# A shared ring of three PSUM banks and regrouped products in a causal attention stage

## The chip, the cores and the metric

The kernel runs on one core of a Trainium2 chip. Its time is device time in microseconds (us), the median of several runs. TensorE (PE) multiplies, with its weight loads (PEld) beside it, VectorE (DVE), ScalarE (ACT) and GpSimd (POOL) do the elementwise work, and SyncE (SP) issues most DMAs. Each engine works through its own queue in order, and engines wait for one another on semaphores.

## The reference

The kernel computes one transformer block with adaptive layer norm: attention on 4 sequences of 1024 tokens with 512 features in 16 heads, then a feed-forward part with 4-bit weights.

```python
h = _layernorm(x) * (1 + ca) + sa
q, k, v = (h @ Wq), (h @ Wk), (h @ Wv)             # 16 heads of 32
scores = einsum('bthd,bshd->bhts', q, k) * tril    # masked scores are 0, not -inf
attn = softmax(scores / T ** 0.5)
x = x + ga * (einsum('bhts,bshd->bthd', attn, v) @ Wo)
x = x + gb * ffn(_layernorm(x) * (1 + cb) + sb)    # dequantised gate/up/down, silu, rms norm
```

A key behind the query counts with score 0, so every row needs its maximum, the share of the keys behind it, and the sum of exponentials to divide by.

## The kernel before

Three parts follow each other: projections and weight decoding (to about 387 us of the span), attention (387 to 1192 us), and the feed-forward part. The change lies in attention.

**Steps and blocks.** Attention runs 16 steps, `n` from 0 to 15, after a short opening (`n = -1`). A step is one sequence and four heads. Its transposed scores (keys down the partitions, queries across) are computed in 12 blocks: blocks 0 to 3 are the queries' first half of 512, with four key tiles, and blocks 4 to 11 the second half, with eight. In blocks 0 to 3 and 8 to 11 the key tile lies on the diagonal, so fewer queries count: 512, 384, 256 and 128 columns, of which TensorE computes no fewer than 256.

**What TensorE does in a block.** Four matmuls `ps_st` (L1125), one per head, each into one bank of a ring of three (`RING`); ScalarE turns each into exponentials `probsT` (L1271). Two blocks later (`LAG = 2`) come the products `ps_o` with the values (L1147) and the sums `ps_sum` with a column of ones (L1145), each of four matmuls of 32 output columns side by side, which the trace shows as eight. Between them stand the *units*: row scores `ps_s` (L174) of the **next** step, 40 a step and three or four a block, of which VectorE takes the row maxima (L187 on the diagonal, L190 elsewhere, both in `maximum`). The `ps_s` banks are two.

The order in a block is written out by hand: scores 0, unit, scores 1, products, unit, scores 2, sums, unit, scores 3, then a small product if the block has one (`MISC`), then the remaining unit.

**Small products.** Six times a step something small goes through one bank, `ps_misc`, and ScalarE reads it after the exponentials of that block: `max` (L1157), the row maxima turned, which ScalarE copies (L1230) and sends by two DMAs of its own queue into the stacked queries (L1234); `weight` (L1160), which it turns into `e0` (L1241); and `behind` (L1164), the values behind a tile, added up in four dependent operations (L1252). Each occurs once per half.

**Half ends.** When the last products of a half are done, VectorE reads `ps_o` and `ps_sum` out (`read_out`, L1297 and L1298) and at once makes the inverses of the sums (`invert`, L1306, L1308, L1310), in blocks 1 and 5, behind the maxima of these blocks. GpSimd multiplies by them (`finish`, L1082, in blocks 2 and 6), ScalarE and GpSimd split the result into a high and a low part, and SyncE stores it. The first product of the next half waits until `ps_o` is read.

**The last step** has no units. It carries the first output projections of the following part instead (`first_project`, `first_turn`), in the two `ps_s` banks.

## Time and profile before

| what | value |
|---|---|
| time, median of 3 runs | 1959.35 us (1957.12 to 1966.18) |
| time of the profiled execution, its span | 1962.62 us, 1960.9 us |
| PE busy | 1809.4 us, 92% |
| DVE busy | 1238.5 us, 63% |
| ACT busy | 898.8 us, 46% |
| POOL busy | 795.5 us, 41% |
| mean granted TensorE clock | 0.963 |
| attention, 387 to 1192 us: PE, DVE, ACT, POOL busy | 757.7, 543.6, 430.4, 279.2 us of 805 |

A row of the timeline gives start and duration in us, engine, line and operation, what it writes and reads, how many instructions are merged in it, and in brackets how long the engine was idle before it and what ended that. Durations of matmuls include their latency, so that successive ones overlap; what a matmul takes of TensorE's time is read from the distance between the starts of two. The granted clock is 1.00 at 2.4 GHz and 0.50 at 1.2 GHz.

### The profile page before, as it was taken

Reading aid. Unit: us, or ns where it says so; the run is one execution under the profiler, and the core shown is the slowest. Engines: PE = TensorE matmul, PEld = TensorE weight load, DVE = VectorE, ACT = ScalarE, POOL = GpSimd, SP = SyncE. Lnnn points to the kernel's source line nnn. Section 1 sums busy time; section 2 is a strip of 40 time slices with the busy share of each in tenths; the row PEclk is TensorE's granted clock in tenths of the full one; section 3 lists DMA queues with packets and bytes.
Section 4 is the critical chain, followed back from the end, with each engine's and each line's share of the span. In section 5 each row is a group of like instructions: output and inputs, shape, how many; then the busy total and the mean of one; then the engine's idle time right before and its main releaser. Section 6 shows DMA issues by size and latency. Waiting matters only on the chain. (4 is left out here: it accounts for less than half of the span.)

```text
span 1960.9 us, 30500 instructions
## 1 busy us (share of the span) xinstructions
PE 1809.4 (92%) x9562; PEld 1178.1 (60%) x9562; DVE 1238.5 (63%) x2664; ACT 898.8 (46%) x1742; POOL 795.5 (41%) x724
## 2 busy tenths in 40 slices
PE   7999999699999999999999986989798979898986
PEld 6787787544444444444444444868586858686775
DVE  6645678457777777777777634565556565656664
ACT  2222322255555555555555533444444444444553
POOL 3100000223333333333333323666566656665765
PEclk9999999799999999999999987999899989999998
DMA  7556646724444444444444224111111111112000
GB/s 273 186 194 220 220 169 205 189 71 116 114 115 114 114 115 114 106 108 107 108 107 107 76 62 124 44 60 33 51 44 60 33 59 36 60 33 64 7 22 22
DMA packets 156335, 199.13 MB, mean 102 GB/s; under 512 B 14195, under 2 KB 80755, under 8 KB 155647
## 3 DMA queue, kind: packets, MB, share of 16 engines
q1 hardware_dynamic: 155646, 196.48, 35.3%
q8 instruction: 83, 1.36, 0.3%
q14 instruction: 94, 0.76, 0.1%
q10 hardware_dynamic: 512, 0.53, 0.1%
HBM read 117.78 MB, written 78.66 MB: 100 GB/s over the span
## 5 line engine op out<-in xcount | busy, mean ns | idle before, releaser
L1271 ACT ACTIVATE probsT<-ps_st 128x512 f32<-128x512 f32 (+3 forms) x768 | 347.8, 493 | 344.9 <-PE ps_st L1125 299.9
L1665 PE MATMUL bank<-h_part,guT 128*128 128x512 f32 x1408 | 399.5, 407 | 46.1 <-ACT acc L1743 14.3
L1858 DVE SCALAR_TENSOR_TENSOR acc<-bank,gsc,acc 128x512 f32<-128x512 f32 x352 | 263.8, 749 | 221.6 <-ACT acc L1743 144.4
L1665 PEld LDWEIGHTS bank<-h_part,guT 128*128 128x128 f32 x1408 | 270.1, 195 | 122.6 <-DVE acc L1858 22.2
L187 DVE CUSTOM_DVE_ANT_0 ps_s<-ps_s,lower 128x128 f32<-128x128 f32 (+1 forms) x480 | 230.6, 509 | 157.4 <-PE ps_s L174 154.3
L1674 PE MATMUL ps_y<-dnT,act_part 128*128 128x512 f32 x1056 | 309.6, 407 | 18.0 <-POOL act_part L1593 8.3
L174 PE MATMUL ps_s<-kstack,qstack 96*128 96x512 f32 (+1 forms) x720 | 280.8, 419 | 13.5 <-DVE mx L190 6.3
L1600 POOL TENSOR_TENSOR acc<-acc,second 128x512 f32<-128x512 f32 x176 | 231.6, 1322 | 151.6 <-DVE acc L1858 148.9
L174 PEld LDWEIGHTS ps_s<-kstack,qstack 96*128 96x128 f32 x720 | 129.8, 190 | 259.4 <-DVE mx L187 115.7
L1125 PE MATMUL ps_st<-qstack,kstack 98*128 98x512 f32 (+2 forms) x768 | 267.6, 365 | 6.0 <-ACT probsT L1271 4.7
L1674 PEld LDWEIGHTS ps_y<-dnT,act_part 128*128 128x128 f32 x1056 | 204.5, 196 | 72.2 <-POOL act_part L1593 11.7
L1067 POOL TENSOR_SCALAR_AFFINE_SELECT probsT<-probsT 128x512 f32<-128x512 f32 x128 | 81.4, 636 | 363.6 <-ACT probsT L1271 363.6
L190 DVE TENSOR_REDUCE mx<-ps_s 128x1 f32<-128x512 f32 x240 | 159.2, 684 | 63.5 <-PE ps_s L174 63.3
L609 PE MATMUL ps_proj<-h_part,w_part 128*128 128x512 f32 x768 | 191.8, 403 | 0.1
L1743 ACT ACTIVATE second<-bank,gsc 128x512 f32<-128x512 f32 x176 | 121.0, 687 | 128.1 <-PE bank L1665 127.2
L1147 PE MATMUL ps_o<-probsT,v_sb 128*32 128x512 f32 (+3 forms) x1536 | 166.1, 505 | 12.2 <-DVE attn L1297 11.6
L1743 ACT ACTIVATE acc<-bank,gsc 128x512 f32<-128x512 f32 x176 | 119.7, 680 | 118.8 <-PE bank L1665 116.9
L1125 PEld LDWEIGHTS ps_st<-qstack,kstack 98*128 98x128 f32 x768 | 146.9, 192 | 41.1 <-ACT probsT L1271 25.4
L1145 PE MATMUL ps_sum<-probsT,ones 128*32 128x512 f32 (+3 forms) x1536 | 166.0, 505 | 0.0
L609 PEld LDWEIGHTS ps_proj<-h_part,w_part 128*128 128x128 f32 x768 | 144.3, 191 | 35.4 <-DVE h_part L714 1.2
L1593 POOL TENSOR_TENSOR act_part<-acc,act_part 128x512 fp32r<-128x512 f32 x88 | 113.4, 1289 | 100.0 <-ACT act_part L1753 99.1
L1607 POOL TENSOR_TENSOR acc<-acc 128x512 f32<-128x512 f32 x88 | 115.2, 1309 | 14.2 <-POOL acc L1600 13.0
(155 smaller groups left out, 2013.2 us busy)
## 6 DMA issues: line engine op xcount, KB each, us to landing
qstack<-q_hi SPq DMA_DIRECT2D x64, 256.0 KB, 4.5
kstack<-k_hi SPq DMA_DIRECT2D x64, 256.0 KB, 5.8
xh<-in_L_attn_x_dram SPq DMA_DIRECT2D x32, 256.0 KB, 4.2
q_hi<-qk_out SPq DMA_DIRECT2D x32, 256.0 KB, 2.3
q_lo<-qk_out SPq DMA_DIRECT2D x32, 256.0 KB, 2.7
k_hi<-qk_out SPq DMA_DIRECT2D x32, 256.0 KB, 2.0
k_lo<-qk_out SPq DMA_DIRECT2D x32, 256.0 KB, 2.4
v_rows<-v_out SPq DMA_DIRECT2D x32, 256.0 KB, 2.0
```

The costliest lines, as they stand in the source:

```text
L174: ins = pe.matmul(bank[:, a * width:(a + 1) * width], qstack[m % 2][0:STACK_K, h, i * P:(i + 1) * P], kstack[m % 2][0:STACK_K, h, first:fi ...
L187: ins = dve.tensor_tensor_reduce(row, row, lower[:, HALF - valid:HALF], 1.0, 0.0 if i < QT - 1 else LOWEST, ALU.mult, ALU.max, accum_out=to)
L609: ins = pe.matmul(bank[:], w[:, c * P:(c + 1) * P], h, start=(z == 0), stop=(z == 3 * KC - 1))
L1125: pe.matmul(ps_st[u % RING][:, at:HALF], kstack[n % 2][0:ROWS, h, j * P:(j + 1) * P], qstack[n % 2][0:ROWS, h, half * HALF + at:(half + 1) ...
L1145: ins = pe.matmul(ps_sum[rows, cols:HALF], ones[:], probsT[blk % RING][:, h, cols:HALF], start=(j == 0), stop=last)
L1147: ins = pe.matmul(ps_o[rows, cols:HALF], v_sb[n % 2][:, j, rows], probsT[blk % RING][:, h, cols:HALF], start=(j == 0), stop=last)
L1271: act.activation(probsT[blk % RING][:, h, at:HALF], ps_st[u % RING][:, at:HALF], ACT.Exp).then_inc(exp_done, 1)
L1600: pool.tensor_tensor(acc[j % 3][:, w, :], acc[j % 3][:, w, :], second[j % 2][:, w, :], ALU.add).then_inc(summed, 1)
L1665: ins = pe.matmul(span.bank(unit)[:], guT[:, g, o:o + P], h_part[y][:, g, :], start=(y == 0), stop=(y == 1))
L1674: ins = pe.matmul(ps_y[a][:], act_part[x][:, j % 3, a * P:(a + 1) * P], dnT[y][:, j, :], start=(j == 0 and z == 0), stop=(j == IC - 1 and ...
L1743: act.activation(to[:, w, :], span.bank(unit)[:], ACT.Copy, scale=gsc[:, o:o + 1]).then_inc(act_freed, 1)
L1858: dve.scalar_tensor_tensor(out=a, in0=span.bank(unit)[:], scalar=gsc[:, o:o + 1], in1=a, op0=ALU.mult, op1=ALU.add).then_inc(dve_freed, 1)
```

## The change

The five banks are dealt out anew: `ps_s` (two) and `ps_misc` (one) become one ring `ps_r` of three, which units and small products take in the order of a list `RESULTS` made beforehand; each waits until the result three places ahead of it has been read (`await_bank`). In a block TensorE now issues the four score matmuls with the units between them, then the remaining unit, then products and sums directly behind each other, then the small product. `max` and `weight` of the second half move from blocks 0 and 1 to blocks 1 and 2. VectorE reads `ps_o` and `ps_sum` where it did, but the three operations of the inverse now stand in the following block, one behind each of its first three maxima, with semaphores of their own. In the last step they stand together.

```diff
+            R_BANKS = 3
-            MISC = {0: ("max", 1), 1: ("weight", 1), 5: ("max", 0), 8: ("weight", 0), 9: ("behind", 1), 10: ("behind", 0)}
+            MISC = {1: ("max", 1), 2: ("weight", 1), 5: ("max", 0), 8: ("weight", 0), 9: ("behind", 1), 10: ("behind", 0)}
-            ps_s = [ps(f"ps_s{i}", [P, HALF], F32) for i in range(2)]
+            ps_r = [ps(f"ps_r{i}", [P, HALF], F32) for i in range(R_BANKS)]
-            ps_misc = ps("ps_misc", [P, HALF], F32)
...
+            RESULTS = []
+            for n in range(-1, STEPS):
+                for blk in range(NBLK):
+                    if 0 <= n < STEPS - 1:
+                        RESULTS += [("rows", n + 1, u) for u in UNITS_OF[blk]]
+                    if blk in MISC and (n >= 0 if blk < 3 else n < STEPS - 1):
+                        RESULTS.append((n,) + MISC[blk])
+            PLACE = {key: k for k, key in enumerate(RESULTS)}
...
+                def await_bank(k):
+                    if k < R_BANKS:
+                        return
+                    old = RESULTS[k - R_BANKS]
+                    if old[0] == "rows":
+                        pe.wait_ge(unit_read, NU * old[1] + old[2] + 1)
+                    else:
+                        pe.wait_ge(misc_read, misc_no(old[0], old[1:]) + 1)
...
                         def next_unit():
                             if units:
                                 u = units.pop(0)
-                                wait(pe, unit_read, NU * (n + 1) + u - 1)
-                                row_scores(pe, ps_s[u % 2], n + 1, u)
+                                await_bank(PLACE["rows", n + 1, u])
+                                row_scores(pe, result_bank(("rows", n + 1, u)), n + 1, u)
 
                         if n >= 0:
-                            transposed_scores(n, blk, 0)
-                            next_unit()
-                            transposed_scores(n, blk, 1)
-                            products(NBLK * n + blk - LAG, sums=False)
-                            next_unit()
-                            transposed_scores(n, blk, 2)
-                            products(NBLK * n + blk - LAG, sums=True)
-                            next_unit()
-                            transposed_scores(n, blk, 3)
-                        if blk in MISC and (n >= 0 if blk < 2 else n < STEPS - 1):
-                            misc(n, MISC[blk])
+                            for h in range(GH):
+                                transposed_scores(n, blk, h)
+                                if h < GH - 1:
+                                    next_unit()
                         while units:
                             next_unit()
+                        if n >= 0:
+                            products(NBLK * n + blk - LAG, sums=False)
+                            products(NBLK * n + blk - LAG, sums=True)
+                        if blk in MISC and (n >= 0 if blk < 3 else n < STEPS - 1):
+                            misc(n, MISC[blk])
...
+                def finish_sums(n, half, z):
+                    if z == 0:
+                        turn_sums(n, half)
+                    elif z == 1:
+                        invert(n, half)
+                    else:
+                        spread_inverses(n, half)
...
-                            for u in UNITS_OF[blk]:
-                                maximum(dve, ps_s[u % 2], n + 1, u)
+                            for z, u in enumerate(UNITS_OF[blk]):
+                                maximum(dve, result_bank(("rows", n + 1, u)), n + 1, u)
+                                if z < 3 and blk == LAG and n >= 1:
+                                    finish_sums(n - 1, 1, z)
+                                if z < 3 and blk == SHORT + LAG:
+                                    finish_sums(n, 0, z)
                             if blk == SHORT - 1:
                                 row_maxima(dve, n + 1, 0, (misc_done, misc_no(n, ("max", 1)) + 1))
                         if n >= 1 and blk == LAG - 1:
                             read_out(n - 1, 1)
-                            invert(n - 1, 1)
+                            read_sums(n - 1, 1)
```

TensorE before, from the last scores of block 5 to the first of block 7 (`ps_st` scores, `ps_s` a unit, `ps_misc<-ident,nbias` the small product `max`, `ps_o` products, `ps_sum` sums):

```order
L1125 MATMUL ps_st<-qstack,kstack 128x512
L1157 MATMUL ps_misc<-ident,nbias 8x128 x4
L174 MATMUL ps_s<-kstack_50,qstack_49 128x512
L1125 MATMUL ps_st<-qstack,kstack 128x512
L174 MATMUL ps_s<-kstack_50,qstack_49 128x512
L1125 MATMUL ps_st<-qstack,kstack 128x512
L1147 MATMUL ps_o<-probsT,v_sb 32x512 x4
L174 MATMUL ps_s<-kstack_50,qstack_49 128x512
L1125 MATMUL ps_st<-qstack,kstack 128x512
L1145 MATMUL ps_sum<-probsT,ones 32x512 x4
L174 MATMUL ps_s<-kstack_50,qstack_49 128x512
L1125 MATMUL ps_st<-qstack,kstack 128x512 x2
```

And now, from the products of block 5 to the sums of block 6 (`ps_r` is a unit or a small product):

```order
L1175 MATMUL ps_o<-probsT,v_sb 32x128 x4
L1173 MATMUL ps_sum<-probsT,ones 32x128 x4
L1186 MATMUL ps_r<-ident,nbias 8x128 x4
L1153 MATMUL ps_st<-qstack,kstack 128x512
L174 MATMUL ps_r<-kstack_50,qstack_49 128x512
L1153 MATMUL ps_st<-qstack,kstack 128x512
L174 MATMUL ps_r<-kstack_50,qstack_49 128x512
L1153 MATMUL ps_st<-qstack,kstack 128x512
L174 MATMUL ps_r<-kstack_50,qstack_49 128x512
L1153 MATMUL ps_st<-qstack,kstack 128x512
L1175 MATMUL ps_o<-probsT,v_sb 32x512 x4
L1173 MATMUL ps_sum<-probsT,ones 32x512 x4
```

Products and sums, which stood between the second and third and the third and fourth score matmul, now stand behind the fourth, without a unit between them, and nothing of 32 columns stands between `max` and the fourth scores of the next block.

TensorE before around the small product `behind` of block 9, to the scores of block 10:

```order
L1145 MATMUL ps_sum<-probsT,ones 32x512 x4
L174 MATMUL ps_s<-kstack,qstack 128x512
L1125 MATMUL ps_st<-qstack_49,kstack_50 128x384
L1164 MATMUL ps_misc<-behind,v_sb 128x128 x4
L174 MATMUL ps_s<-kstack,qstack 128x512
L1125 MATMUL ps_st<-qstack_49,kstack_50 128x256
L174 MATMUL ps_s<-kstack,qstack 128x512
L1125 MATMUL ps_st<-qstack_49,kstack_50 128x256
L1147 MATMUL ps_o<-probsT,v_sb 32x512 x4
```

And now:

```order
L1175 MATMUL ps_o<-probsT,v_sb 32x512 x4
L1173 MATMUL ps_sum<-probsT,ones 32x512 x4
L1194 MATMUL ps_r<-behind,v_sb 128x128 x4
L1153 MATMUL ps_st<-qstack_49,kstack_50 128x256
L174 MATMUL ps_r<-kstack,qstack 128x512
L1153 MATMUL ps_st<-qstack_49,kstack_50 128x256
L174 MATMUL ps_r<-kstack,qstack 128x512
L1153 MATMUL ps_st<-qstack_49,kstack_50 128x256
L174 MATMUL ps_r<-kstack,qstack 128x512
L1153 MATMUL ps_st<-qstack_49,kstack_50 128x256
L1175 MATMUL ps_o<-probsT,v_sb 32x512 x4
```

The third unit behind `behind` takes the bank that `behind` took, and again four scores follow it before the products.

VectorE before, from the last maximum of block 5:

```order
L190 TENSOR_REDUCE mx<-ps_s 128x1
L1297 TENSOR_TENSOR attn<-ps_o,rest 128x512
L1298 TENSOR_TENSOR total<-ps_sum,total 128x512
L1306 TENSOR_REDUCE few<-total 128x16
L1308 RECIPROCAL few<-few 128x16
L1310 STREAM_TRANSPOSE total<-few 128x512
L190 TENSOR_REDUCE mx<-ps_s 128x1 x3
```

And now:

```order
L190 TENSOR_REDUCE mx<-ps_r 128x1
L1326 TENSOR_TENSOR attn<-ps_o,rest 128x512
L1347 TENSOR_TENSOR total<-ps_sum,total 128x512
L190 TENSOR_REDUCE mx<-ps_r 128x1
L1333 TENSOR_REDUCE few<-total 128x16
L190 TENSOR_REDUCE mx<-ps_r 128x1
L1338 RECIPROCAL few<-few 128x16
L190 TENSOR_REDUCE mx<-ps_r 128x1
L1343 STREAM_TRANSPOSE total<-few 128x512
```

The three operations of the inverse moved behind the first three maxima of block 6.

## Rows read from the trace of the kernel before

**Rows 1.** Busy us by stretch: PE, PEld, DVE, ACT, POOL, clock, DMA share, GB/s.

```profile
701.43:750.00 48.57, 46.71 (x315) 21.28 (x314) 34.69 (x96) 26.97 (x62) 17.37 (x18) 1.00 0.47 113
```

**Rows 2.** Timeline of TensorE: start, duration, line, tile, [idle before].

```profile
700.49 0.42 PE L1145 MATMUL ps_sum<-probsT,ones 128*32 128x128 f32 x8
700.85 0.51 PE L174 MATMUL ps_s<-kstack,qstack 96*128 96x256 f32 x2
...
709.31 0.40 PE L1125 MATMUL ps_st<-qstack,kstack 98*128 98x512 f32 x1
709.64 1.07 PE L1145 MATMUL ps_sum<-probsT,ones 128*32 128x512 f32 x8
710.64 0.50 PE L174 MATMUL ps_s<-kstack,qstack 96*128 96x512 f32 x1
710.98 0.40 PE L1125 MATMUL ps_st<-qstack,kstack 98*128 98x512 f32 x1
711.22 0.40 PE L174 MATMUL ps_s<-kstack,qstack 96*128 96x512 f32 x1
```

**Rows 3.** Timeline of TensorE, the end of attention: sums behind products.

```profile
1179.87 1.08 PE L1147 MATMUL ps_o<-probsT,v_sb 128*32 128x256 f32 x8
1180.72 1.08 PE L1145 MATMUL ps_sum<-probsT,ones 128*32 128x256 f32 x8
```

**Rows 4.** Timeline of TensorE, the longest idle time of a step.

```profile
703.73 1.06 PE L1147 MATMUL ps_o<-probsT,v_sb 128*32 128x512 f32 x8 [0.76 <-DVE attn L1297]
```

**Rows 5.** Timeline of all engines around `max`, its reader, and the following scores.

```profile
701.43 0.60 PE L1157 MATMUL ps_misc<-ident,nbias 128*8 128x128 f32 x4
701.78 0.48 PE L174 MATMUL ps_s<-kstack,qstack 96*128 96x512 f32 x1
702.12 0.57 ACT L1230 ACTIVATE cT<-ps_misc 8x512 fp32r<-8x512 f32 x1
704.04 1.08 ACT L1271 ACTIVATE probsT<-ps_st 128x512 f32<-128x512 f32 x2 [1.35 <-issue]
...
735.42 1.64 ACT L1271 ACTIVATE probsT<-ps_st 128x384 f32<-128x384 f32 x4 [1.33 <-PE ps_sum L1145]
735.97 0.44 PE L1125 MATMUL ps_st<-qstack,kstack 98*128 98x384 f32 x1 [0.18 <-ACT probsT L1271]
```

**Rows 6.** Timeline of all engines around `behind` and the scores of block 10.

```profile
720.22 1.05 PE L1164 MATMUL ps_misc<-behind,v_sb 128*128 128x128 f32 x8
721.02 0.48 PE L174 MATMUL ps_s<-kstack,qstack 96*128 96x512 f32 x1
721.31 1.57 ACT L1252 ACTIVATE vbehind<-ps_misc,vbehind 128x128 f32<-128x128 f32 x4 [0.40 <-PE ps_misc L1164]
721.34 0.28 PE L1125 MATMUL ps_st<-qstack,kstack 98*128 98x256 f32 x1
...
721.69 0.28 PE L1125 MATMUL ps_st<-qstack,kstack 98*128 98x256 f32 x1
722.77 1.15 ACT L1271 ACTIVATE probsT<-ps_st 128x256 f32<-128x256 f32 x3
```

**Rows 7.** Groups of instructions, 620 to 1180 us: count, busy, mean ns.

```profile
L1306 DVE TRANSPOSE_TENSOR_REDUCE few<-total 128x16 f32<-128x512 f32 x22 | 15.7, 712 | 0.8
```

**Rows 8.** Busy us by stretch, as rows 1: last step, its end, feed-forward part.

```profile
1122.00:1124.30 2.30, 1.21 (x11) 0.52 (x10) 1.67 (x3) 1.23 (x4) 1.32 (x2) 1.00 0.90 315
1124.40:1131.10 6.70, 6.70 (x25) 2.62 (x25) 1.19 (x3) 2.12 (x6) 1.27 (x3) 0.50 0.12 43
1179.40:1182.00 2.60, 2.60 (x27) 1.32 (x29) 2.21 (x4) 1.19 (x2) 0.00 (x0) 0.50 0.00 0
1390.60:1397.30 6.70, 3.12 (x10) 1.60 (x10) 3.47 (x6) 1.97 (x4) 5.29 (x6) 1.00 0.00 1
```

**Rows 9.** Timeline of TensorE, one wait in each of these parts.

```profile
1123.62 0.44 PE L1125 MATMUL ps_st<-qstack,kstack 98*128 98x384 f32 x1 [1.09 <-ACT probsT L1271]
...
1394.93 0.72 PE L1665 MATMUL bank<-h_part,guT 128*128 128x512 f32 x2 [2.03 <-ACT acc L1743]
```

More of the change, by code:

```diff
@@ L953, in adaln_block @@
             o_read = sem("o_read")
[L954 removed]
+            few_done = sem("few_done")
+            few_inverted = sem("few_inverted")
             inv_done = sem("inv_done")
@@ L1152, in misc @@
                     what, half = key
-                    wait(pe, misc_read, misc_no(n, key))
+                    await_bank(PLACE[(n,) + key])
+                    bank = result_bank((n,) + key)
                     if what == "max":
@@ L1156, in misc @@
                         for t in range(SHORT):
-                            ins = pe.transpose(ps_misc[0:NPART * GH, t * P:(t + 1) * P], nbias[:, t].rearrange("p z h -> p (z h)").bitcast(F32), ident[:])
+                            ins = pe.transpose(bank[0:NPART * GH, t * P:(t + 1) * P], nbias[:, t].rearrange("p z h -> p (z h)").bitcast(F32), ident[:])
                     elif what == "weight":
-                        ins = pe.matmul(ps_misc[:], pick_r[:], cT[:], start=True, stop=True)
+                        pe.wait_ge(misc_read, misc_no(n, ("max", half)) + 1)
+                        ins = pe.matmul(bank[:], pick_r[:], cT[:], start=True, stop=True)
                     else:
@@ L1163, in misc @@
                         for t in range(SHORT):
-                            ins = pe.matmul(ps_misc[:, t * P:(t + 1) * P], v_sb[(n + 1) % 2][:, half * SHORT + t, :], behind[:], start=True, stop=True)
+                            ins = pe.matmul(bank[:, t * P:(t + 1) * P], v_sb[(n + 1) % 2][:, half * SHORT + t, :], behind[:], start=True, stop=True)
                     ins.then_inc(misc_done, 1)
@@ L1240, in misc @@
                             act.wait_ge(ones_done, 2 * GH)
-                        ins = act.activation(e0[:], ps_misc[:], ACT.Exp)
+                        ins = act.activation(e0[:], bank[:], ACT.Exp)
                     else:
@@ L1271, in _ @@
                                 act.activation(probsT[blk % RING][:, h, at:HALF], ps_st[u % RING][:, at:HALF], ACT.Exp).then_inc(exp_done, 1)
-                        if blk in MISC and (n >= 0 if blk < 2 else n < STEPS - 1):
+                        if blk in MISC and (n >= 0 if blk < 3 else n < STEPS - 1):
                             misc(n, MISC[blk])
@@ L1297, in read_out, with turn_sums, invert, spread_inverses @@
                     dve.tensor_tensor(attn[:, half, :], ps_o[:], rest[half][:], ALU.add).then_inc(o_read, 1)
[L1298 to L1303 removed]
+                def turn_sums(n, half):
                     dve.wait_ge(o_read, 2 * (2 * n + half + 1))
                     wait(dve, inv_done, 2 * n + half)
[L1306 to L1310 removed]
+                    dve.tensor_reduce(few[:], total[half][:].rearrange("p (c i) -> p c i", i=SQ), AX_X, ALU.max, apply_transpose=True).then_inc(few_done, 1)
+                def invert(n, half):
+                    dve.wait_ge(few_done, 2 * n + half + 1)
+                    dve.reciprocal(few[:], few[:]).then_inc(few_inverted, 1)
+                def spread_inverses(n, half):
+                    dve.wait_ge(few_inverted, 2 * n + half + 1)
+                    dve.transpose(total[half][:].rearrange("p (c i) -> p c i", i=SQ), few[:].unsqueeze(2).broadcast_to([P, HALF // SQ, SQ])).then_inc(inv_done, 1)
+                def read_sums(n, half):
+                    dve.wait_ge(o_read, 2 * (2 * n + half) + 1)
+                    dve.tensor_tensor(total[half][:], ps_sum[:], total[half][:], ALU.add).then_inc(o_read, 1)
+                def finish_sums(n, half, z):
[5 more added lines that the diff above has]
+                        spread_inverses(n, half)
                 def first_residual(a):
@@ L1343, in _ @@
                             read_out(n - 1, 1)
-                            invert(n - 1, 1)
+                            read_sums(n - 1, 1)
+                        if n == STEPS - 1 and blk == LAG:
+                            for z in range(3):
+                                finish_sums(n - 1, 1, z)
+                        if n == STEPS - 1 and blk == SHORT + LAG:
+                            for z in range(3):
+                                finish_sums(n, 0, z)
                         if n == STEPS - 1 and blk in FIRST_WO:
@@ L1361, in _ @@
                 read_out(STEPS - 1, 1)
-                invert(STEPS - 1, 1)
+                read_sums(STEPS - 1, 1)
+                for z in range(3):
+                    finish_sums(STEPS - 1, 1, z)
         dnT.append(fsb("dnT1", [P, IC, D], F32R))
```

39 lines of the change are left out of this document (18 added, 21 removed).

## The prediction, made before the changed kernel ran

> **What bounds the kernel now.** I read the page's busy shares first, then busy time by stretch, then TensorE's timeline through one step with all starts, and ScalarE's beside it. The reader is to see that a step of attention takes 48.57 us and TensorE is busy for 46.71 of them, against 34.69 on VectorE and 26.97 on ScalarE [rows 1]. So TensorE sets the step, and what its own order costs is paid in full.
>
> That order is dear in one place. From the start of sums 512 columns wide to the next unit there are 1.00 us (709.64 to 710.64), at 128 columns 0.36 (700.49 to 700.85) [rows 2]. So 128 columns cost 0.64 / 3 = 0.213, and 0.15 of every departure from the 32-column products streams nothing. Going in costs 0.33 instead of the 0.24 between scores and unit: 0.09. The first step after costs 0.34 instead of 0.24: 0.10, since the next weight load is not covered [rows 2]. One visit to the 32-column products thus costs 0.15 + 0.09 + 0.10 = 0.34 beside its streaming, and a block makes two visits, one for products and one for sums.
>
> The rest of TensorE's step is idle: 48.57 - 46.71 = 1.9 us, in short waits for VectorE and ScalarE, the longest 0.76 for the read-out of `ps_o` [rows 4].
>
> **The change part by part.**
>
> *One visit instead of two.* It holds only if sums behind products need no departure of their own. At the end of attention they stand so already: sums start 0.85 behind products of 256 columns (1179.87 to 1180.72) [rows 3]. At a clock of 0.50 [rows 8] their streaming alone is 2 x 2 x 0.213 = 0.85, so nothing is lost between them. Twelve visits a step go: 12 x 0.34 = 4.1 us.
>
> *Old waits.* `ps_o` is read while the block's scores and units still run, since its products now come 1 us later; three banks instead of two cover the units' short waits. I let all 1.9 go, and 0.1 for the uncovered load behind each of about five waits: 2.4.
>
> *Small products.* All six now stand directly behind the sums and share that departure. I take 0.1 for each, 0.6 a step, an estimate between nothing and the 0.34 of a whole visit. Together the order gives back 4.1 + 2.4 + 0.6 = 7.1 us a step.
>
> *New waits.* This is what the change adds, though no wait is written for it. The fourth scores of a block need the bank of the first, so the first exponential of the same block. Until now products and sums, 2 us of them, lay between; now only three pairs of scores and unit do. Where ScalarE is late at the start of a block, TensorE stops in front of the fourth scores, and products and sums, which could have run, are queued behind them.
>
> ScalarE is late behind `max`: it takes it up 0.69 after its start (701.43 to 702.12) and starts its next exponential 1.92 later (704.04), as it issues the two DMAs itself. How exactly the fourth scores then hang on the first exponential is seen once in the step: exponentials start at 735.42, the fourth scores at 735.97 with a wait of 0.18 [rows 5]. That is 0.55 later for 384 columns; a row of two at 1.08 against four at 1.64 says about 0.1 more for 512, and I take 0.1 less for 256, another for 128.
>
> - Block 6, behind `max`, 512 columns: ready 0.69 + 1.92 + 0.65 = 3.26 after `max` starts. TensorE gets there after 0.35 (701.43 to 701.78), three pairs of 0.48 and 0.10 for the uncovered load: 1.89. Wait 1.4.
> - Block 2, behind the other `max`, 256 columns: ready at 0.69 + 1.92 + 0.45 = 3.06; a pair is 0.35 (721.34 to 721.69) [rows 6], so TensorE is there at 0.35 + 1.05 + 0.10 = 1.50. Wait 1.6.
> - Blocks 10 and 11, behind `behind`: ScalarE starts 1.09 after it (720.22 to 721.31), the next exponential 1.46 later (722.77) [rows 6]; ready at 1.09 + 1.46 + 0.45 = 3.00 and 2.90. TensorE is there at 0.80 + 1.05 + 0.10 = 1.95. Waits 1.0 and 0.9. The third unit wants the bank of `behind`, which is read at 1.09 + 1.57 = 2.66; that wait lies inside these.
> - Behind `weight` ScalarE has one operation like an exponential, which ends before the fourth scores come: nothing.
>
> Together 4.9, with 0.1 of uncovered load each 5.3 us a step. The bounds: nothing, if ScalarE is earlier than the rows say, and twice 0.7 more, if `weight` waits too.
>
> *VectorE's inverses.* GpSimd and ScalarE need them one block later than they come today; 0.71 for the first of the three [rows 7] between two maxima delays a bank that is needed only three results later. I take nothing; if it is not covered, see the rivals.
>
> *Last step.* It has no units, its blocks hang on exponentials and a DMA, and the order of products there shifts no more than it saves: nothing, within 3 us.
>
> *The clock.* A wait can lower TensorE's clock. In the last step a wait of 1.09 us for this same exponential [rows 9] was followed by 6.70 us at 0.50, after 1.00 [rows 8]: 3.4 us lost if TensorE stays busy. In the feed-forward part a wait of 2.03 us [rows 9] lies in a stretch that stays at 1.00 throughout [rows 8]. The 0.76 of the step shown left it at 1.00 [rows 1, 4]. So the new waits of 0.9 to 1.6 lie where it can go either way. Behind each stands a full 512-column visit or a full `behind` before it, denser work than around the fall of the last step. I take about one fall in fifteen of the 60 new waits, four, and 2.5 us each, between 1.7 (only the visit behind the wait, 4 x 2 x 0.213, at half speed) and 3.4: 10 us. The ends are none and 60 x 3.4 = 204.
>
> *Sum.* 15 steps x (7.1 - 5.3) = 27 us gained, less 10 for the clock: 17. The profiled execution took 1962.6 us for its span of 1960.9; 1962.6 - 17 = 1945.6. The runs' median is 1959.35, 3.3 lower; I forecast 1943, between the two.
>
> **The rivals.**
>
> *The clock falls behind the long waits (slower).* Both waits behind `max` are longer than the 1.09 that lowered it. If each of the 30 does: 30 x 3.4 = 102, so 1962.6 - 27 + 102 = 2038. From 27 / 3.4 = 8 falls on the change loses. For it speaks the last step, against it the feed-forward stretch [rows 8, 9]. Chance 0.15 that there are more than eight.
> The Trainium skill has a rule for this in TensorE: Matmul & The Clock Gate, section "A second HAM failure mode: psum-queue depth-cycling": a kernel that cycles through PSUM banks idles between its groups of matmuls so often that the clock swings between its levels. By that rule this rival is the outcome, near 2038; the trace agrees for one such wait and not for the others.
>
> *VectorE's queue reaches TensorE (slower).* If the three operations of an inverse, at up to 0.71 each, each delay a bank that TensorE waits for, that is 2 x 2.1 = 4.3 a step, 64 in 15 steps: 1962.6 - 17 + 64 = 2010. VectorE has 34.7 us of work [rows 1] in a step that shrinks to 46.8, and units now come in bursts. Against it: three banks, and 1.7 us of products in every block in which it catches up. Chance 0.07.
>
> *The new waits do not come.* Then all 7.1 x 15 = 107 is gained: 1856. For it speaks that today's wait is only 0.18; against it, that this wait ends just where the arithmetic puts it [rows 5]. Chance 0.08.
>
> *It evens out.* The visits' gain goes whole into waits, because `weight` adds 0.7 twice a step (21 us), or the small products share nothing (9 us): 1955 to 1966. Chance 0.15.
>
> **How the numbers follow.** The forecast has 0.55, with a range of its own from 1925 to 1957 by the number of falls, of which a small part counts as no change. A measurement here tells apart about 0.5%, so below 1949.6 is faster and above 1969.1 slower. Faster: 0.52 of the forecast and 0.08, 0.60. No change: 0.03 and most of the evening out with a few falls, 0.20. Slower: 0.20 from the first two rivals less what stays within the bound, and more falls. The range from 1908 to 1972 leaves out most of the full gain and of the many falls.
>
> **What would show it.** In the changed profile the sums should start 0.85 behind products of 512 columns, and one departure of 0.15 should remain in a block. The fourth `ps_st` of blocks 2, 6, 10 and 11 should carry waits of about 1.6, 1.4, 1.0 and 0.9 for ScalarE's exponentials; the wait of 0.76 for the read-out should be gone, and no wait for VectorE should have taken its place. The step should take 46.8 us where the clock holds. The forecast is wrong if the granted clock in attention falls in most steps, if the fourth scores do not wait, or if units wait for maxima behind the inverses.

## The result: faster by 2.5%, about three times the forecast

The changed kernel takes 1914.03 us in the median of four runs (1909.88 to 1917.49), the kernel before 1962.76 in its four; the ratio is 0.9751, 95% interval 0.971 to 0.9792. The forecast was 1943 us. The profiled executions differ by 52.7 us, 1962.62 to 1909.88, where the prediction's sum had 17. Of all executions behind the times below one ran far apart, 2820.12 us at a mean clock of 0.557 in experiment 5, and that experiment's ratio leaves it out.

From here on "turn" is one pass through the loop of the feed-forward part, and a step of attention is measured from one `behind` to the next. The stretches of the changed kernel's trace are one step, the last step with what follows it until the feed-forward part, and the feed-forward part (from, to, length, then busy us of PE, PEld, DVE, ACT, POOL, the granted clock, DMA share, GB/s):

```profile
700.39:746.85 46.46, 42.40 (x318) 23.03 (x314) 31.83 (x95) 26.05 (x62) 17.40 (x18) 1.00 0.50 119
1082.88:1152.44 69.56, 49.08 (x345) 26.31 (x342) 26.58 (x46) 25.16 (x57) 21.33 (x22) 0.91 0.24 77
1152.44:1908.20 755.76, 695.21 (x2912) 547.04 (x2912) 451.09 (x660) 360.71 (x589) 476.76 (x390) 0.96 0.16 48
```

The same two last stretches before:

```profile
1118.04:1192.32 74.28, 55.34 (x342) 26.99 (x341) 28.49 (x50) 26.33 (x58) 22.07 (x23) 0.84 0.23 73
1192.32:1960.90 768.58, 699.62 (x2912) 549.81 (x2912) 450.34 (x660) 360.82 (x589) 476.60 (x390) 0.95 0.16 47
```

A step takes 46.46 instead of 48.57 us [rows 1]; steps 1 to 14 give 29.3 us together. The first step is 4.9 shorter (51.2 to 46.35; in the one the clock falls to 0.50 once more, for 6.8 us, and in the other it does not), the last 4.7, the opening 1.0. And the feed-forward part, whose code nobody touched, is 12.8 us shorter: a quarter of the gain lies outside the changed code.

Inside a step the prediction's picture is there. The sums start 0.88 behind products of 512 columns, and TensorE stops four times for ScalarE (start, duration, line, operation, in brackets the idle time before and what ended it):

```profile
703.21 0.50 PE L174 MATMUL ps_r<-kstack,qstack 96*128 96x512 f32 x1 [0.84 <-ACT vbehind L1281]
...
703.80 1.07 PE L1175 MATMUL ps_o<-probsT,v_sb 128*32 128x512 f32 x8
704.68 1.04 PE L1173 MATMUL ps_sum<-probsT,ones 128*32 128x512 f32 x8
...
708.47 0.50 PE L174 MATMUL ps_r<-kstack,qstack 96*128 96x512 f32 x1 [0.83 <-ACT vbehind L1281]
...
718.68 0.38 PE L1153 MATMUL ps_st<-qstack,kstack 98*128 98x256 f32 x1 [1.21 <-ACT probsT L1300]
...
732.77 0.50 PE L1153 MATMUL ps_st<-qstack,kstack 98*128 98x512 f32 x1 [1.20 <-ACT probsT L1300]
```

These four, 4.08 us, are all of the step's idle time (46.46 - 42.40 = 4.06). Busy time has fallen by 4.31, and the wait of 0.76 for `ps_o` [rows 4] is gone.

A turn of the feed-forward part holds two steps, each from one first projection (`bank<-woT,attn_part`) to the next. Of the six that can be measured so, two took 100.2 and 100.4 us before, and 93.3 to 94.4 is what all others take, then and now. At the end of a turn the trace of before has this:

```profile
1403.90 0.85 PE L1674 MATMUL ps_y<-dnT,act_part 128*128 128x512 f32 x3
1406.77 1.32 PE L1665 MATMUL bank<-h_part,guT 128*128 128x512 f32 x4 [2.01 <-issue]
1410.25 0.79 PE L1674 MATMUL ps_y<-dnT,act_part 128*128 128x512 f32 x1 [2.16 <-issue]
```

"issue" is time in which the profile shows nothing to wait for. At the same place after, no idle time is marked:

```profile
1363.03 0.85 PE L1731 MATMUL ps_y<-dnT,act_part 128*128 128x512 f32 x3
1363.72 1.09 PE L1722 MATMUL bank<-h_part,guT 128*128 128x512 f32 x4
1364.64 0.85 PE L1731 MATMUL ps_y<-dnT,act_part 128*128 128x512 f32 x3
```

The two pages differ in a row that is easily passed over, q8, one of the two queues that load instructions (packets, MB, share). Before:

```profile
q8 instruction: 83, 1.36, 0.3%
```

and after:

```profile
q8 instruction: 65, 1.06, 0.2%
```

In the two turns behind the loop's first branch back to its start, q8 has this before (1403 to 1792 us), and no packet at all after (1364 to 1739):

```profile
q8 instruction: 18, 0.29, 0.3%
```

The heads of the pages give 30500 and 30530 instructions. So the changed kernel has 30 more instructions and loads 18 packets fewer. The instructions of the trace show where the 30 are: a second wait ahead of `weight`, on the reading of `max`, which TensorE takes as an instruction of its own, 31 times in the kernel; one fewer stands ahead of `behind`.

### The profile page after: what moved, and what is told of

Its sections match the earlier page's. It is cut to its first block and busy times, and to the rows that moved or that the text cites. A ratio compares the mean times of both kernels' runs of the same rounds, so it can differ in the third digit from the quotient of the medians.

```text
span 1908.2 us, 30530 instructions
## 1 busy us (share of the span) xinstructions
PE 1730.6 (91%) x9562; PEld 1199.1 (63%) x9562; DVE 1196.6 (63%) x2664; ACT 883.7 (46%) x1742; POOL 796.6 (42%) x724
## 5 line engine op out<-in xcount | busy, mean ns | idle before, releaser
L1300 ACT ACTIVATE probsT<-ps_st 128x512 f32<-128x512 f32 (+3 forms) x768 | 321.8, 494 | 185.7 <-PE ps_st L1153 162.7
L1153 PE MATMUL ps_st<-qstack,kstack 98*128 98x512 f32 (+2 forms) x768 | 287.8, 380 | 45.5 <-ACT probsT L1300 40.3
L187 DVE CUSTOM_DVE_ANT_0 ps_r<-ps_r,lower 128x128 f32<-128x128 f32 (+1 forms) x480 | 223.3, 517 | 158.1 <-PE ps_r L174 158.0
L174 PE MATMUL ps_r<-kstack,qstack 96*128 96x512 f32 (+1 forms) x720 | 240.7, 367 | 24.9 <-ACT vbehind L1281 24.9
L190 DVE TENSOR_REDUCE mx<-ps_r 128x1 f32<-128x512 f32 x240 | 156.8, 680 | 71.3 <-PE ps_r L174 71.3
L174 PEld LDWEIGHTS ps_r<-kstack,qstack 96*128 96x128 f32 x720 | 137.5, 191 | 56.2 <-ACT vbehind L1281 34.5
L1173 PE MATMUL ps_sum<-probsT,ones 128*32 128x512 f32 (+3 forms) x1536 | 159.0, 486 | 0.0
```

What stands on the lines that cost most here:

```text
L174: ins = pe.matmul(bank[:, a * width:(a + 1) * width], qstack[m % 2][0:STACK_K, h, i * P:(i + 1) * P], kstack[m % 2][0:STACK_K, h, first:fi ...
L187: ins = dve.tensor_tensor_reduce(row, row, lower[:, HALF - valid:HALF], 1.0, 0.0 if i < QT - 1 else LOWEST, ALU.mult, ALU.max, accum_out=to)
L1153: pe.matmul(ps_st[u % RING][:, at:HALF], kstack[n % 2][0:ROWS, h, j * P:(j + 1) * P], qstack[n % 2][0:ROWS, h, half * HALF + at:(half + 1) ...
L1173: ins = pe.matmul(ps_sum[rows, cols:HALF], ones[:], probsT[blk % RING][:, h, cols:HALF], start=(j == 0), stop=last)
L1300: act.activation(probsT[blk % RING][:, h, at:HALF], ps_st[u % RING][:, at:HALF], ACT.Exp).then_inc(exp_done, 1)
```

## The experiments

**1. The kernel before with its code moved.** Is the feed-forward part's share the place of its code, chance, or the state that attention leaves?

```diff
 (before)
+                for _ in range(60):
+                    pe.wait_ge(table_done, 1)
                 pe.wait_ge(table_done, 3)
```

> The kernel before with 60 more waits at the start of attention, on a semaphore that stands high already; they are 30 more instructions in TensorE's queue, as many as the change adds, and lie in time in which TensorE waits for its tables. Nothing else differs. Theory (the feed-forward part's 12.9 us come from where its loop lies in TensorE's code, which the 30 added instructions move): the feed-forward part takes 756 instead of 769 us, its two steps of 100 us become 94, instruction packets of queue q8 fall from 83 to about 65, the steps of attention stay at 48.6, and the time falls by about 13, to 1947 to 1950. Rival (the two stalls come by chance from one execution to the next): the feed-forward part between 756 and 769 without a rule, the packets about 83 where it stalls, the median of the runs within 0.3% of before. Rival (the changed attention leaves the feed-forward part in a better state, by its DMAs or its clock): 769, 83 packets, no change.

Measured: 1945.85 us against 1959.59 in the same comparison, ratio 0.9933 (0.9909 to 0.9956). Its step, last step and feed-forward part:

```profile
1012.51:1061.09 48.58, 46.71 (x315) 21.22 (x315) 34.73 (x95) 26.97 (x62) 17.36 (x18) 1.00 0.44 106
1118.68:1188.54 69.86, 51.41 (x342) 25.54 (x341) 28.52 (x50) 26.33 (x58) 22.05 (x23) 0.88 0.25 78
1188.54:1943.20 754.66, 694.15 (x2912) 545.98 (x2912) 450.96 (x660) 360.99 (x589) 477.03 (x390) 0.96 0.16 48
```

Steps as before, feed-forward part as after, 65 packets. The place of the code is shown: 13.7 us of the median (9 to 18 by the interval), with attention untouched. The last step is also 4.4 shorter, though nothing in it changed; so most of the 4.7 there need not be the change's either.

**2. The changed kernel with its code moved.**

```diff
 (after)
+                for _ in range(128):
+                    pe.wait_ge(table_done, 1)
                 pe.wait_ge(table_done, 3)
```

> The changed kernel with 128 more waits of the same kind at the same place, 64 more instructions in TensorE's queue. TensorE takes about 1740 instructions a turn of the loop, and 16,758 instructions came in 65 packets, 258 to a packet, so a turn is 6.8 packets. Theory (the loop stays resident where it touches seven packets and no eighth, which leaves some 50 positions out of 256; 30 earlier does not fit, as the kernel before shows, so 64 later cannot either): the feed-forward part takes 769 instead of 756 us, with two steps of about 100, packets of q8 rise from 65 to about 83, steps of attention 46.5, time about 1923. Rivals of chance and of the changed attention: 756, 65 packets, 1910 to 1914.

Measured: 1916.47 us, ratio 0.9771 (0.9743 to 0.9799); feed-forward part 755.8, 65 packets. My theory of exactly seven packets falls: the loop stays 64 instructions later too. By the way two steps are longer, each with 3.4 us at a clock of 0.50. In the first the fall comes at 539.0, just behind one of the new waits; the row is that step's (clock 0.96), and it costs 48.18 - 46.45 = 1.7:

```profile
520.30:568.48 48.18, 44.08 (x319) 23.24 (x315) 31.83 (x95) 26.09 (x62) 17.43 (x18) 0.96 0.48 114
```

**3. Only the joined visit, on the kernel before.**

```diff
 (before)
-                            transposed_scores(n, blk, 1)
-                            products(NBLK * n + blk - LAG, sums=False)
...
+                        while units:
+                            next_unit()
+                        if n >= 0:
+                            products(NBLK * n + blk - LAG, sums=False)
+                            products(NBLK * n + blk - LAG, sums=True)
```

> The kernel before with one part of the change alone: products and sums directly behind each other after the last unit, then the small product. Two banks for units and one for small products stay, max and weight stay in blocks 0 and 1, the three operations of the inverse stay together in blocks 1 and 5. No instruction is added, so the feed-forward part should keep its 769 us. Theory (the joined visit alone makes the gain of the step): steps of 46.5, time about 1925. Rival (the third bank is needed for it): the units now come 0.48 us apart and a maximum takes 0.72, so with two banks the third and fourth unit of a block wait 0.2 to 0.5 for their bank, 2 to 5 us a step: steps of 48.5 to 51.5, time 1955 to 2005. I lean to the rival, at about 49.

Measured: 2062.21 us, ratio 1.0528 (1.0496 to 1.056). The rival holds, and more strongly than I had it. A step, and the longest wait, from another step:

```profile
1032.99:1087.62 54.63, 47.93 (x318) 23.57 (x315) 34.30 (x95) 27.12 (x62) 17.35 (x18) 0.94 0.37 94
```

```profile
744.02 0.50 PE L174 MATMUL ps_s<-kstack,qstack 96*128 96x512 f32 x1 [2.07 <-DVE mx L190]
```

With two banks a unit waits for VectorE, which is at the read-out and the inverses just then, and the granted clock falls in every step, 6.8 us at 0.50. It does not fall behind this longest wait, though. In the same step the stretch at 0.50 begins 21 us earlier, behind waits of 0.37 and 0.61 in block 1, and the stretch with the wait of 2.07 holds 1.00:

```profile
723.00:729.80 6.80, 5.37 (x20) 2.35 (x23) 4.57 (x11) 2.04 (x5) 2.39 (x3) 0.50 0.27 80
729.90:760.00 30.10, 26.90 (x182) 12.38 (x174) 19.82 (x50) 15.83 (x32) 9.33 (x9) 1.00 0.39 100
```

The feed-forward part is at 768.6 with 83 packets, as no instruction was added.

**4. The joined visit ahead of the long waits**, on the changed kernel, in blocks 2, 6, 10 and 11.

```diff
 (after)
+            EARLY_VISIT = (2, 6, 10, 11)
...
                             for h in range(GH):
                                 transposed_scores(n, blk, h)
+                                if h == 2 and blk in EARLY_VISIT:
+                                    products(NBLK * n + blk - LAG, sums=False)
+                                    products(NBLK * n + blk - LAG, sums=True)
                                 if h < GH - 1:
                                     next_unit()
...
-                        if n >= 0:
+                        if n >= 0 and blk not in EARLY_VISIT:
```

> The changed kernel, with products and sums in blocks 2, 6, 10 and 11 moved ahead of the block's third unit and fourth scores; in the other eight blocks they stay at the end. Theory (the waits of the fourth scores for the block's first exponential, 1.21, 1.20, 0.84 and 0.83 us a step, come only because products and sums stand behind them): the waits are covered by the two microseconds of products and sums, 4.1 us a step less about 0.5 because weight and behind in blocks 2 and 10 no longer share a departure: steps of about 42.9, times 15 that is 54 us, time about 1858. Rival (ScalarE is late anyway, and TensorE waits for it at the next scores instead): steps of 45.5 to 46.5, time 1895 to 1914. Rival (products of blocks 2 and 6 now wait for VectorE to read ps_o, 0.7 us twice a step): steps of about 44.3, time about 1879. The feed-forward part stays at 756, since no instruction is added.

Measured: 1842.27 us, ratio 0.9392 (0.936 to 0.9424). A step:

```profile
674.00:716.13 42.13, 41.88 (x319) 22.86 (x315) 31.96 (x95) 26.46 (x62) 17.37 (x18) 1.00 0.56 131
```

Idle time falls from 4.06 to 0.25, and busy time by another 0.5 where I had counted 0.5 more. So the four waits came only because work that could run stood behind the one matmul that could not. This version beats both kernels.

**5. Inverses at once**, on the changed kernel.

```diff
 (after)
-                                if z < 3 and blk == SHORT + LAG:
-                                    finish_sums(n, 0, z)
...
                             read_sums(n, 0)
+                            for z in range(3):
+                                finish_sums(n, 0, z)
```

> The changed kernel with the three operations of the inverse put back directly behind the read-out of ps_o and ps_sum, in blocks 1 and 5; ring, order of products and small products as changed. Theory (where the inverses stand does not matter, VectorE has slack): steps of 46.5, time 1910 to 1915. Rival (VectorE's queue reaches TensorE): the three take 0.70 + 0.24 + 0.70 = 1.64 us a half, and the read-outs now end only as the next block begins, so that block's first maxima start 3.1 us into it and its fourth unit, which needs the bank of the first, waits 0.5 to 1.6 us: 1 to 3.3 us a step, steps of 47.5 to 49.8, time 1926 to 1964. I lean to the rival at its low end, about 47.5. The feed-forward part keeps its 756 us, since TensorE's queue is the same.

Measured: 1914.71 us, ratio 0.9772 (0.9739 to 0.9805). A step:

```profile
1028.83:1075.42 46.59, 42.49 (x319) 23.11 (x315) 32.59 (x95) 26.07 (x62) 17.39 (x18) 1.00 0.30 78
```

No change against the changed kernel's 46.46: the placing of the inverses is worth nothing here, and my leaning to the rival was wrong. While VectorE makes them, TensorE stands at the wait of 1.20 in block 6 and then does 2 us of products.

**6. Two visits again**, on the changed kernel (three banks and placed inverses stay).

```diff
 (after)
-                        if n >= 0:
-                            products(NBLK * n + blk - LAG, sums=False)
-                            products(NBLK * n + blk - LAG, sums=True)
...
+                            transposed_scores(n, blk, 1)
+                            products(NBLK * n + blk - LAG, sums=False)
+                            next_unit()
+                            transposed_scores(n, blk, 2)
+                            products(NBLK * n + blk - LAG, sums=True)
```

> The changed kernel with two visits to the 32-column products in a block again, as before: scores, unit, scores, products, unit, scores, sums, unit, scores, last unit, small product. Three shared banks and the placed inverses stay. Theory (one visit instead of two is worth about 4 us of busy time a step, and the waits of the fourth scores come only with it): busy time back to 46.7, no wait of 0.8 to 1.2 us at the fourth scores, old short waits mostly covered by the third bank: steps of 46.9 to 47.6, time 1915 to 1930. Rival (the third bank does nothing alone): steps of 48.6, time 1946 with the feed-forward part at 756. Rival (the visits cost nothing, and the gain is the bank's): steps below 46.

Measured: 1907.78 us, ratio 0.9743 (0.9718 to 0.9768):

```profile
1026.81:1073.26 46.45, 45.84 (x315) 21.41 (x314) 33.43 (x96) 27.04 (x63) 17.41 (x18) 1.00 0.31 78
```

The same step as the changed kernel's, with 3.44 more busy and 3.45 less idle. On three banks, joining the visits moves time from one column to the other and gains nothing.

**7. Longer waits**, to test the rival of the clock.

```diff
 (after)
+            MORE = (512, 448)
...
+                        for z, w in enumerate(MORE):
+                            act.activation(spare[z][:], bank[0:NPART * GH, 0:w], ACT.Copy)
                         act.activation(cT[:], bank[0:NPART * GH, :], ACT.Copy).then_inc(misc_read, 1)
```

> The changed kernel, in which ScalarE makes two more copies of the turned maxima, 512 and 448 columns into tiles that nobody reads, ahead of the one it sends, so that it is 1.1 to 1.2 us later at the start of blocks 2 and 6. Theory (such a wait costs its length and the granted clock holds): the waits of the fourth scores there grow from 1.2 to 2.3, steps from 46.5 to 48.8, time about 1947, no stretch at 0.50 in the steps. Rival (a wait of that length lowers TensorE's clock each time, which I priced at 1.7 to 3.4 us a fall): steps of 52 to 56, time 1995 to 2055, with a stretch at 0.50 of 3.4 to 6.8 us behind each such wait.

Measured: 2004.74 us, ratio 1.0233 (1.0205 to 1.0261). The rival holds: steps of 51.4 and 54.5. In block 2 of one of them, and the stretches before and behind:

```profile
810.70 0.50 PE L174 MATMUL ps_r<-kstack,qstack 96*128 96x512 f32 x1 [0.77 <-ACT cT L1263]
812.41 0.58 PE L1155 MATMUL ps_st<-qstack,kstack 98*128 98x256 f32 x1 [1.21 <-ACT probsT L1304]
```

```profile
801.00:811.80 10.80, 9.18 (x79) 5.66 (x79) 8.99 (x37) 6.25 (x16) 5.53 (x6) 1.00 0.87 183
811.90:822.10 10.20, 9.69 (x41) 3.57 (x41) 4.94 (x12) 3.46 (x10) 3.75 (x4) 0.50 0.05 13
```

The longer delay splits into two waits with one unit between them, 1.98 us together, and 10.2 us at 0.50 follow. Every step has such stretches, 6.8 to 13.6 us.

**8. The kernel before once more.**

> The kernel before once more, for a second profile. Theory of the place in the code: 83 packets of instructions again, the feed-forward part 769 us with its two steps of 100 us again. What I take for chance should differ: the last step of attention took 74.3 us in the first profile and 69.9 in the run with TensorE's code moved, where attention is the same code, so about 70 here too; the first step 49 to 51. Rival (the last step belongs to the order before, and 74.3 comes again).

Measured: 1957.89 us in its one run; 83 packets, feed-forward part 768.85, two steps of 100.3 again. The last step took 72.36, the first 48.2, under the 49 to 51 expected. So the feed-forward part's stalls belong to the program, and the last step varies between executions: 74.3, 72.4 and 69.9 with the same code of attention. My 70 and the rival's 74.3 are both missed; 72.4 lies between.

**9. The joined visit in the middle of each block, with two banks.**

```diff
 (before)
-                            transposed_scores(n, blk, 1)
-                            products(NBLK * n + blk - LAG, sums=False)
...
+                                if h == 2:
+                                    products(NBLK * n + blk - LAG, sums=False)
+                                    products(NBLK * n + blk - LAG, sums=True)
```

> The kernel before with products and sums joined, as in the run with the joined visit alone, but ahead of each block's third unit and fourth scores, in all twelve blocks. Two banks for units, one for small products and the inverses stay as before. Theory (the joined visit needs the third bank only because it leaves the units 0.48 us apart, closer than VectorE's 0.72 a maximum; in the middle of the block it lets VectorE catch up): steps of 42 to 44.5, time about 1865 to 1890 with the feed-forward part at 769. Rival (two banks are too few in any order, since the third and fourth unit again follow each other): steps of 47 to 52, time 1935 to 2010.

Measured: 1924.06 us, ratio 0.9827 (0.9795 to 0.9859). Its step:

```profile
1029.88:1076.17 46.29, 43.74 (x315) 22.52 (x314) 33.69 (x96) 26.20 (x63) 17.39 (x18) 1.00 0.30 78
```

Between both expectations: the visit in the middle saves 8.3 us a step against its end, but 2.55 us of waits stay, most of them for VectorE's maxima.

**10. The joined visit in the middle of each block, with three banks.** As experiment 4, with `EARLY_VISIT = range(NBLK)`.

> The changed kernel with products and sums ahead of the third unit and fourth scores in all twelve blocks instead of four. Theory (only the four blocks behind a late ScalarE had a wait to cover, and elsewhere the place of the visit costs nothing but the departure that small products share in blocks 1, 5, 8 and 9): steps of 42.1 to 43.5, time 1842 to 1863. Rival (with the visit in the middle the last unit of a block and the next block's first unit follow each other closely, or ps_o is read late, and new waits come): steps of 44 to 46.

Measured: 1843.57 us, ratio 0.9408 (0.9376 to 0.944):

```profile
926.44:968.64 42.20, 42.20 (x316) 22.80 (x315) 32.44 (x96) 26.28 (x63) 17.42 (x18) 1.00 0.52 122
```

The theory holds: 0.07 a step between four blocks and twelve. TensorE is idle no more.

**11. The changed kernel's code moved further.** As experiment 2, with 256 waits, 128 instructions.

> The changed kernel with 128 more instructions in TensorE's queue ahead of attention instead of 64. The feed-forward part took 756 us at the change's place and 64 later, and 769 at 30 earlier, which is the same place as 226 later if places repeat with the packets of about 256. Theory (the loop is lost only where its branch lies late in its last packet): 756 us and 65 packets still, or, if the border lies between 64 and 128 later, 769 and 83. In both cases nothing between, and steps of 46.5 as before.

Measured: 1918.03 us in its one run, 84 packets, feed-forward part 762.9. Packets as where it stalls, but only half the price: a turn's end shows one stall where before had two.

```profile
1368.64 1.23 PE L1724 MATMUL bank<-h_part,guT 128*128 128x512 f32 x4 [2.06 <-issue]
1369.67 1.48 PE L1733 MATMUL ps_y<-dnT,act_part 128*128 128x512 f32 x3
```

"Nothing between" was wrong.

**12. The third bank alone.** Experiments 5 and 6 together: two visits, inverses at once, and the shared ring.

> Two visits to the products in a block as before, the inverses at once as before, and of the change only the shared ring of three banks with its order of results (and with it max and weight of the second half one block later, and the last unit ahead of the small product). Theory (the third bank alone gives the step's 2.1 us): steps of 46.5, time 1908 to 1912 with the feed-forward part at 756. Rival (it takes the placed inverses too, since in this order they stand between the read-out and the next block's maxima while units are already coming): steps of 47 to 48.6, time 1915 to 1942.

Measured: 1906.9 us, ratio 0.9729 (0.9705 to 0.9753):

```profile
1026.81:1073.26 46.45, 45.84 (x317) 21.40 (x316) 34.08 (x96) 27.04 (x63) 17.39 (x18) 1.00 0.31 78
```

The ring gives the whole step, together with the order of results that came with it (`max` and `weight` of the second half one block later, the last unit ahead of the small product); these two were not tried apart. The changed kernel has nothing beyond it: experiments 6 and 12 even lie 6 and 7 us below its 1914.03, though the intervals of the ratios overlap.

The steps side by side, in us (PE busy in brackets):

| | two visits | one, at the block's end | one, ahead of the third unit |
|---|---|---|---|
| two banks and one | 48.57 (46.71) | 54.63 (47.93) | 46.29 (43.74) |
| shared ring of three | 46.45 (45.84) | 46.46 (42.40) | 42.20 (42.20), in four blocks 42.13 (41.88) |

## Why the prediction was wrong

The sign was right, the size not. Two terms of the sum failed: one that stood in it, the clock (10 us lost, 0 measured), and one that it left out, the feed-forward part (12.8 us gained). Beside each term what was measured, in us (minus is gained; the first four a step):

| term | predicted | measured | from |
|---|---|---|---|
| visits and small products | -4.7 | -3.4 | PE busy, experiments 6 and after |
| old waits | -2.4 | -2.1 (1.25 idle, 0.87 busy) | step, before and experiment 12 |
| new waits | +5.3 | +3.5 | PE idle, experiments 6 and after |
| a step | -1.8 | -2.1 | steps 1 to 14 |
| 15 steps | -27 | -31.4 | 15 x 2.09, the mean of steps 1 to 14 |
| clock in the steps | +10 | 0 | no stretch at 0.50 in them |
| feed-forward part | not in the sum | -12.8 | the third stretch of each |
| last step | 0 ± 3 | -4.7 | the second stretch of each |

With 2.8 of the first step beyond its 2.1 and 1.0 of the opening the measured terms make the 52.7 of the profiled executions. Of the medians' 48.7, the 15 steps (31.4) and the place of the code (13.7, experiment 1) are 45.1; what the profiles have beyond that is largely a last and a first step that were slow in that execution of before.

**The feed-forward part (left out, and wrong).** The sum went step by step through attention and took it for granted that the code behind it keeps its time. It doesn't keep its place. From one branch back to the next the trace has 1725 instructions of TensorE. Where this loop lay before, TensorE loaded it again behind each branch back and stalled there, 2.01 and 2.16 us, with 6.8 us at 0.50 from between the two on; 30 instructions further it is loaded once. The Trainium skill tells of this in Runtime: NRT & Kernel Launch, section "Instruction fetch mechanics": instructions are streamed in blocks of 16 KiB, and a taken branch to a target outside the two pages held then has to wait for a load. The trace agrees with the blocks (1.36 MB in 83 packets) and, for the kernel before, with the wait; in the changed kernel the branch goes back over the same 1725 instructions, nine packets where they are loaded again, and nothing is loaded, so here TensorE holds more than two such blocks. Experiment 1 gives the price, 13.7 us. The diff alone couldn't tell the sign, but the row q8, the six steps with two of 100 us and the "issue" in front of them could all be read ahead, and a place that can change either way belonged in the range.

**The clock (wrong by its size).** I counted four falls of 2.5. The changed kernel's profile has none in its steps. Experiments 2, 5 and 11 have the same four waits in a step, and two, one and no fall, 1.7 us each: three falls in 240 waits over four executions, some 1.3 us an execution, and all three stand behind the wait of block 2. I had priced them by the one wait of 1.09 in the last step [rows 9], in another stage. And I misread one of my rows against a fall: the stretch around the wait of 2.03 [rows 8, 9] ends just before the clock fell there too:

```profile
1397.40:1400.80 3.40, 3.40 (x8) 2.73 (x9) 3.40 (x4) 1.71 (x4) 2.34 (x2) 0.50 0.19 75
```

For a clock that holds only the wait of 0.76 then spoke, so that few falls came was in part luck. The rival that every long wait lowers the clock (2038) was wrong for this kernel and close: with 0.6 to 0.8 us more of wait in blocks 2 and 6 (experiment 7) it comes in every step, and the time is 2004.74. The Trainium skill (TensorE: Matmul & The Clock Gate, "A second HAM failure mode: psum-queue depth-cycling") tells of a measured kernel that cycles through PSUM banks and idles between its groups of matmuls so often that the clock swings between its levels. Experiments 3 and 7 agree, with 6.8 to 13.6 us at 0.50 in every step; the changed kernel, which cycles through its banks too, does not.

**One visit instead of two (right in kind, a quarter too large, and worth nothing net).** A visit saves at most 0.29 and not 0.34 (3.44 over 12, with the small products' share in it), and the waits that it brings eat just that. The prediction had this balance at -4.7 + 5.3 and so a loss of 0.6; it is 0.0.

**The new waits (right blocks, a fifth too large).** 1.6, 1.4, 1.0 and 0.9 were forecast, 1.21, 1.20, 0.84 and 0.83 came. In blocks 10 and 11 it is the third unit that waits, for the bank of `behind`, and the fourth scores then find theirs free; the prediction had put the wait at the scores.

**The old waits (right in sum).** 2.4 against 2.1, and this is the whole gain of a step: experiment 12 has it without the other parts. Not all 1.9 of idle time went, though, but 1.25; the other 0.87 is busy time, where the prediction had 0.5; why it is more was not tried. A look at the sum would have told that: it was its only positive remainder.

**VectorE's inverses (right, nothing).** Experiment 5, and experiment 12 beside 6. That rival does live, but with two banks: experiment 3's wait of 2.07 stands behind them.

**The last step.** The 4.7 lie outside the 3 allowed. Executions of the kernel before have 69.9, 72.4 and 74.3 there, those in the changed order 69.6 to 71.0, and those of experiments 6 and 12, with two visits, 68.5 and 68.8. Ahead of that step's last 20 us the clock is at 0.50 for 13.6 us in the execution with 74.3, 10.2 in that with 72.4, and 6.8 in that with 69.9 and in the changed kernel's. So 1.9 to 4.4 us of it is the chance of one execution; that the joined visits cost one or two us there fits these runs but wasn't tried alone.

**What stays open:** what else than its length decides whether a wait lowers the clock, and where in a packet the loop may lie. It stays in place at the change's position and 64 later, and is loaded again 128 later at half the price and at the 226 later that equal 30 earlier if places repeat by packet, which was assumed and not tried.

## What to carry to other kernels

An extra buffer and a new order are two changes: here the third bank, with the places of the small products that came with it, gives all that the pair gives, the order alone costs 5%, and the order is worth 4.3 us a step once the joined work stands in front of the wait and not behind it. Where work that could run stands behind an instruction that must wait, move it ahead before shortening anything. And where a kernel ends in a loop, look at its instruction packets before and after: code that nobody changed can move the time by more than the measurement tells apart.

## What was not expected of the hardware

- Thirty more instructions of TensorE ahead of attention, all of them waits, are worth 13.7 us, because of where they push a loop of 1725 instructions: 65 packets instead of 83.
- The end of a turn can stall once or twice, 12.8 us or 7.1 in all with nearly the same number of packets (83 and 84).
- One wait of 1.2 us a block left the granted clock at 1.00 nearly always; two waits that add up to 1.8 or 2.0, with one matmul between them, were followed by 0.50 in every step of experiment 7. In experiment 3 two waits of 0.37 and 0.61, again with one matmul between them, were followed by 0.50, and a single one of 2.07 was not: the length of a wait alone does not tell.
